# TensorE: the tail path behind the test, the later stages written into both paths, and loads ahead of SyncE's jump

### What does this kernel compute?

```python
x = x + _L0_xattn_ref(_layernorm(x), ctx, mask, norm_w, wq, wk, wv, wo, wg)
x = x + _L0_ffn_ref(_layernorm(x), ...)

# _L0_xattn_ref
x = rmsnorm(hidden_states, norm_w)
q = (x @ wq.T).reshape(B, L, NH, HD)
k = (memory_tokens @ wk.T).reshape(B, M, NH, HD)
v = (memory_tokens @ wv.T).reshape(B, M, NH, HD)
attn = jnp.einsum('blhd,bmhd->bhlm', q, k) * scale
attn = jnp.where(memory_mask[:, None, None, :], attn, -jnp.inf)
attn = jnp.nan_to_num(jax.nn.softmax(attn, axis=-1), nan=0.0)
out = jnp.einsum('bhlm,bmhd->blhd', attn, v).reshape(B, L, C) @ wo.T
return jax.nn.sigmoid(x @ wg.T) * out

# _L0_ffn_ref
thought = x_norm[:, -1, :] @ agg_w + agg_b
for _ in range(K_STEPS):
    t = jax.nn.gelu(layer_norm(thought) @ d1_w + d1_b, approximate=False)
    thought = thought + (t @ d2_w + d2_b)
broadcast = (thought @ bc_w + bc_b)[:, None, :]
return layer_norm(x + jax.nn.sigmoid(x @ gate_w + gate_b) * broadcast)
```

### Which lines change?

On SyncE the tail path's context, the small tables `vecs` and `ident`, the first four batches of x, `wq` and `pick` are issued ahead of the test, in that order; the full path loads its own context over the tail's once that has landed. On TensorE the test is turned round, so that the tail path stands right behind it, and all that came after both paths (thought steps, output) becomes a function that is written into both.

```diff
             load_w("wk", wk)
+            load_ctx(tail, 0)
+            sp.dma_start(vecs[:, :, :], a["vecs"]).then_inc(vecs_loaded, 16)
+            sp.dma_start(ident[:, :], a["ident"]).then_inc(ident_loaded, 16)
+            for b in range(GB):
+                load_x(b, 1, x_first_loaded[b])
+            load_w("wq", a_raw)
+            sp.dma_start(pick[:, :], a["pick"]).then_inc(pick_loaded, 16)
 
             def attend(geo):
-                load_ctx(geo, 0)
-                for b in range(GB):
-                    load_x(b, 1, x_first_loaded[b])
-                sp.dma_start(ident[:, :], a["ident"]).then_inc(ident_loaded, 16)
-                load_w("wq", a_raw)
-                sp.dma_start(vecs[:, :, :], a["vecs"]).then_inc(vecs_loaded, 16)
-                sp.dma_start(pick[:, :], a["pick"]).then_inc(pick_loaded, 16)
+                if geo.full:
+                    sp.wait_ge(ctx_loaded, 16)
+                    load_ctx(geo, 0)
                 load_mask_row(geo)
                 load_rest(geo)
...
-                        [(w_loaded["wk"], 16), (ctx_loaded, 16 * i + 16)], first, last, bank)
+                        [(w_loaded["wk"], 16), (ctx_loaded, 16 * (i + (2 if geo.full else 1)))], first, last, bank)
...
-            branch(pe, tail_part, full_part)
-            pe.wait_ge(filled, 2)
+            def steps_and_output():
+                pe.wait_ge(filled, 2)
...
+                each_out(pe, back)
+
+            pe.wait_ge(flag_set, 1)
+            seen = pe.value_load(flag[0:1, 0:1], min_val=0, max_val=1)
+            with pe.If(seen < 1):
+                tail_part()
+                steps_and_output()
+            with pe.Else():
+                full_part()
+                steps_and_output()
```

More of the change, by code:

```diff
@@ L862, in turn_thought, with gate_products, add_parts, think @@
-            def turn_thought(i):
-                wait_apart("pe", pe, th_normed, i + 1)
-                for k in range(KD):
-                    t = pe.transpose(ps_pt[:, 1, k * B:(k + 1) * B], th_norm[:, k * P:(k + 1) * P], ident[0:B, 0:B])
-                t.then_inc(tht_done, 1)
[L869 to L883, removed]
+            def steps_and_output():
+                pe.wait_ge(filled, 2)
+                parts_of_gate = 3 * KD
+                def gate_products(n, first, count):
+                    for i in range(first, first + count):
+                        m, j = divmod(i, parts_of_gate)
+                        if j == 0:
+                            pe.wait_ge(kept["fg"], KD * n + m - 1)
+                            pe.wait_ge(tr2_used, GB * n + GB)
+                        lhs, rhs = in_parts(fg_h, fg_l, *x2_parts(n), m)[j]
+                        mm = pe.matmul(ps_mm[m % 2][:, 0:GL], lhs, rhs, start=(j == 0), stop=(j == parts_of_gate - 1))
+                        if j == parts_of_gate - 1:
+                            mm.then_inc(done["fg"], 1)
+                def turn_thought(i):
+                    wait_apart("pe", pe, th_normed, i + 1)
+                    for k in range(KD):
+                        t = pe.transpose(ps_pt[:, 1, k * B:(k + 1) * B], th_norm[:, k * P:(k + 1) * P], ident[0:B, 0:B])
+                    t.then_inc(tht_done, 1)
+                def add_parts(i):
+                    pe.wait_ge(down_kept, i + 1)
+                    pe.matmul(ps_pv[0:B, :], pick[:, :], parts, start=True, stop=True).then_inc(th_ready, 1)
+                def think(s):
+                    n, half = 2 + s // 2, s % 2
+                    turn_thought(s + 1)
+                    if half == 0:
+                        turn_x2(n, 0)
+                    else:
+                        gate_products(n, 17, 4)
+                    pe.wait_ge(tht_ready, s + 2)
+                    for k in range(KD):
+                        for j in range(FJ):
+                            mm = pe.matmul(ps_s[32 * j:32 * j + 32, 0, :], th_t[:, k, :], d1[:, k, j * D:(j + 1) * D],
+                                           start=(k == 0), stop=(k == KD - 1))
+                    mm.then_inc(up_done, 1)
+                    if half == 0:
+                        turn_x2(n, 1)
+                    else:
+                        gate_products(n, 21, 2)
+                    for h in range(2):
+                        pe.wait_ge(up_kept, 2 * s + h + 1)
+                        if h:
+                            pe.wait_ge(th_kept, s + 1)
+                        for i in range(2):
+                            t = pe.transpose(hid_bank[h][:, i * P:(i + 1) * P],
+                                             hid[:, (2 * h + i) * P:(2 * h + i + 1) * P], ident[:, :])
+                        t.then_inc(upt_done, 1)
+                    if half == 0:
+                        turn_x2(n, 2)
+                    else:
+                        gate_products(n, 23, 3)
+                    pe.wait_ge(w_loaded["d2"], 32)
+                    for i in range(KD):
+                        pe.wait_ge(hid_ready, 2 * s + i // 2 + 1)
+                        for j in range(FJ):
+                            mm = pe.matmul(ps_s[32 * j:32 * j + 32, 1, :], hid_t[:, KD * i + j, :], d2[:, KD * j + i, :],
+                                           start=(i == 0), stop=(i == KD - 1))
+                    mm.then_inc(down_done, 1)
+                    if half == 0:
+                        turn_x2(n, 3)
+                    else:
+                        gate_products(n, 26, 4)
+                    add_parts(s + 1)
+                    if half == 0:
+                        gate_products(n, 0, 17)
+                    else:
+                        gate_products(n, 30, 18 if n == 2 else 6)
+                bank_use.update({0: ("fg", KD - 1), 1: ("fg", KD)})
+                pe.wait_ge(kept["o"], KD * NG)
+                gate(1, 0)
+                gate(1, 1)
+                turn_thought(0)
+                gate(1, 2, 0, 4)
+                pe.wait_ge(w_loaded["agg"], 16)
+                pe.wait_ge(row_loaded, 16 * 2)
+                pe.wait_ge(bias_row_loaded, 32)
+                pe.wait_ge(hid_zeroed, 3)
+                pe.wait_ge(tht_ready, 1)
+                for k in range(KD):
+                    mm = pe.matmul(ps_s[32 * k:32 * k + 32, 1, :], th_t[:, k, :], agg[:, k, :], start=True, stop=True)
+                mm.then_inc(down_done, 1)
+                gate(1, 2, 4, 9)
+                add_parts(0)
+                gate(1, 2, 9)
+                gate(1, 3)
+                pe.wait_ge(w_loaded["d1"], 32)
+                for s in range(STEPS):
+                    think(s)
+                pe.wait_ge(th_kept, STEPS + 1)
+                for k in range(KD):
+                    t = pe.transpose(ps_pt[:, 1, k * B:(k + 1) * B], thought[:, k * P:(k + 1) * P], ident[0:B, 0:B])
+                t.then_inc(tht_done, 1)
+                gate_products(3, 36, 3)
+                pe.wait_ge(w_loaded["bc"], 16)
+                pe.wait_ge(tht_ready, STEPS + 2)
@@ L884, in think @@
                 for k in range(KD):
-                    for j in range(FJ):
-                        mm = pe.matmul(ps_s[32 * j:32 * j + 32, 0, :], th_t[:, k, :], d1[:, k, j * D:(j + 1) * D],
-                                       start=(k == 0), stop=(k == KD - 1))
+                    mm = pe.matmul(ps_s[32 * k:32 * k + 32, 0, :], th_t[:, k, :], bc[:, k, :], start=True, stop=True)
                 mm.then_inc(up_done, 1)
[L889 to L974, removed]
@@ L976, in _, with back @@
-            each_out(pe, back)
+                gate_products(3, 39, 4)
+                pe.wait_ge(up_kept, 2 * STEPS + 1)
+                for m in range(KD):
+                    mm = pe.matmul(ps_pv[:, m * B:(m + 1) * B], hid[:, m * P:(m + 1) * P], pick[:, :], start=True,
+                                   stop=True)
+                mm.then_inc(bc_done, 1)
+                gate_products(3, 43, 5)
+                def back(g, s):
+                    i = GB * g + s
+                    pe.wait_ge(lifted, i + 1)
+                    if not is_first(g):
+                        pe.wait_ge(out_ready, i - GB + 1)
+                    for k in range(KD):
+                        t = pe.transpose(back_bank[s][0:L, k * P:(k + 1) * P], lift[:, s, k, :], ident[:, :])
+                    t.then_inc(back_done, 1)
```

### What does the profiler show before the change?

The page is one execution under the profiler, slowest core; times in us unless marked ns, Lnnn a source line. Parts: engine busy times, 40 slices in busy tenths (PEclk is TensorE's granted clock), DMA queues, the critical chain, the costliest instruction groups (busy, mean ns, idle before and its releaser), DMA issues.

```text
span 400.1 us, 7907 instructions
## 1 busy us (share of the span) xinstructions
PE 354.2 (89%) x2975; PEld 276.3 (69%) x2976; DVE 265.3 (66%) x522; ACT 179.2 (45%) x384; POOL 116.2 (29%) x123
## 2 busy tenths in 40 slices
PE   1999989999999999999999999799999999984541
PEld 0687877789788799789689888699755365342320
DVE  1767888308898346899453988865367456138996
ACT  1375555631654432564441456721141122139892
POOL 1220623162424030434130243802000100008784
PEclk9999999999999999999999999999999999996555
DMA  6965040000020000020000011193750000101333
GB/s 220 336 160 123 4 180 2 1 2 2 2 75 0 2 1 0 0 74 0 0 0 2 2 56 52 28 393 116 309 219 2 2 0 2 41 2 42 87 98 103
DMA packets 6850, 27.36 MB, mean 68 GB/s; under 512 B 1190, under 2 KB 1318, under 8 KB 5278
## 3 DMA queue, kind: packets, MB, share of 16 engines
q1 hardware_dynamic: 6814, 26.90, 19.9%
HBM read 23.58 MB, written 3.28 MB: 67 GB/s over the span
## 4 chain that ended last, share of the span: by engine, by line
PE 59%; DVE 16%; ACT 13%; issue 8%; POOL 3%; DVEq 0%; DMA 0%; ACTq 0%; POOLq 0%
PE ps_mm L487 34%; PE ps_mm L858 5%; PE ps_heads L910 4%; PE ps_heads L886 3%; PE ps_heads L621 3%; DVE kv_arena L1487 3%; DVE probs_t L1485 2%; ACT c_arena L1320 2%; DVE probs_t L1495 2%; ACT kv_arena L1088 2%; ACT kv_arena L1045 2%; PE ps_pv L635 2%; ACT kv_arena L1079 2%; DVE kv_arena L1841 2%; PE ps_heads L607 1%
## 5 line engine op out<-in xcount | busy, mean ns | idle before, releaser
L1902 POOL TENSOR_TENSOR kv_arena<-kv_arena,probs_t 100x720 f32<-100x720 f32 x32 | 45.6, 1427 | 76.8 <-DVE probs_t L1500 75.6
L1079 ACT ACTIVATE kv_arena<-kv_arena 100x720 f32<-100x720 f32 x32 | 25.6, 801 | 62.1 <-DVE kv_arena L1487 62.1
L487 PE MATMUL ps_mm<-c_arena,wkv_arena 128*128 128x360 f32 x128 | 43.1, 475 | 0.0
L1870 POOL TENSOR_TENSOR ctx_l<-c_arena,ctx_h 128x384 fp32r<-128x384 f32 (+5 forms) x24 | 16.0, 696 | 56.4 <-ACT ctx_h L1056 56.4
L1495 DVE TENSOR_REDUCE probs_t<-kv_arena 100x8 f32<-100x720 f32 x32 | 28.7, 896 | 4.0 <-ACT kv_arena L1079 4.0
L1485 DVE TENSOR_REDUCE probs_t<-ps_heads 100x8 f32<-100x720 f32 x32 | 28.9, 902 | 3.7 <-PE ps_heads L607 3.6
L487 PEld LDWEIGHTS ps_mm<-c_arena,wkv_arena 128*128 128x128 f32 x128 | 23.1, 192 | 11.1 <-issue 1.3
L1487 DVE TENSOR_TENSOR kv_arena<-ps_heads,probs_t 100x720 f32<-100x720 f32 x32 | 29.0, 908 | 1.1
L1508 DVE SCALAR_TENSOR_TENSOR t_arena<-t_arena,ps_mm 128x400 f32<-128x400 f32 x16 | 9.1, 570 | 30.2 <-PE ps_mm L487 30.2
L621 PE MATMUL ps_heads<-ident,kv_arena 100*90 100x100 f32 x256 | 27.4, 249 | 0.8 <-DVE kv_arena L1487 0.4
L1088 ACT ACTIVATE kv_arena<-ps_heads 90x800 f32<-90x800 f32 x32 | 26.6, 830 | 3.0 <-PE ps_heads L621 2.9
(11 more groups left out here) (197 smaller groups left out, 865.4 us busy)
## 6 DMA issues: line engine op xcount, KB each, us to landing
w_arena<-in_d SPq DMA_DIRECT2D x2, 2048.0 KB, 8.0
kv_arena<-in_d SPq DMA_DIRECT2D x2, 2048.0 KB, 11.2
out<-kv_arena SPq DMA_DIRECT2D x16, 200.0 KB
c_arena<-in_ctx_tail SPq DMA_DIRECT2D x4, 720.0 KB, 5.0
x<-in_x SPq DMA_DIRECT2D x1, 2400.0 KB
wkv_arena<-in_wk SPq DMA_DIRECT2D x1, 1024.0 KB, 5.2
a_arena<-in_wq SPq DMA_DIRECT2D x1, 1024.0 KB, 9.9
stage<-in_wv SPq DMA_DIRECT2D x1, 1024.0 KB, 9.9
```

The lines of the kernel that those rows point to most:

```text
L487: mm = pe.matmul(ps_mm[bank][0:rows, 0:cols], lhs, rhs, start=(n == 0), stop=(n == len(mats) - 1))
L1079: act.activation(w, w, ACT.Exp, scale=SCALE).then_inc(raised, 1)
L1870: s = pool.tensor_tensor(low, raw, high.bitcast(F32), ALU.subtract)
L1902: pool.tensor_tensor(w, w, inv, ALU.mult).then_inc(divided, 1)
```

### How long did it take before?

| what | value |
| --- | --- |
| time, median of 3 runs | 402.28 us (401.84 to 402.5) |
| the profiled execution's own time | 401.86 us |
| its span | 400.1 us |
| TensorE matmul busy | 354.2 us (89%) |
| TensorE weight load busy | 276.3 us (69%) |
| VectorE busy | 265.3 us (66%) |
| ScalarE busy | 179.2 us (45%) |
| GpSimd busy | 116.2 us (29%) |
| DMA, loads and stores, share of 16 engines | 19.9% |

### What was expected?

The prediction took the kernel as bound by TensorE almost everywhere; 0.8 us from loads and 0.2 us from vecs bring the query products 1.0 us earlier: 402.3 - 1.0 = 401.3 us, 8 in 10 between 399.6 and 403.0.

### Faster or slower?

New time over old: 0.9971, so close to no change.

| | before | changed |
| --- | --- | --- |
| median time | 402.56 us (401.63 to 404.03, 18 runs) | 401.33 us (400.88 to 402.87, 18 runs) |
| profiled execution: time, span | 401.86 us, 400.1 us | 401.53 us, 399.6 us |
| matmul busy | 354.2 us | 357.0 us |

The ratio is 0.9971, with a 95% interval of 0.9961 to 0.998: faster by 1.2 us.

A forecast was written before the change was run, and what follows sets the result against it.

The forecast's parts named there:

- TensorE's 5.5 us from the flag to its first matmul was mostly the jump: At the start: most of 5.5 us was the jump to far code; falling straight through, heating starts near 4.5 us.
- the loads would give about 0.8 us: Load queues between wk and the context: filling the 1.5 us dip to 183 GB/s brings all later loads about 0.8 us earlier.
- 0.2 us by moving the small table vecs ahead of x: Split of wq, ahead of the query products: with vecs loaded before the x rows, another 0.2 us can go.
- everything behind would follow by 1.0 us: From the query products to the end: they start about 1.0 us earlier and everything behind moves with them.
- the way to a slower result: Key products: heating ends 2 us too early, first sixteen (5.22 us) take up to twice as long, 405 us; slower 0.15.
- writing the steps and the output twice puts no work on the path: Thought steps and output, after both paths: writing them into each adds no work on the path taken.

### Why was the prediction right in its time, and where its sum was not?

**The main cause.** The forecast was 401.3 us; 401.33 us was measured, against 402.56 us before. The change makes the kernel faster because TensorE's query products start earlier: its key products, which come ahead of them, start earlier, and the loads that they need land earlier; the 377 us behind the start of the query products are the same in every trace (376.9 to 377.3 us) unless a jump is put there. In the changed kernel the key products started at 8.83 us, in three traces of the kernel before at 10.9 to 11.4 us; the query products at 22.61 us against 23.04, 24.21 and 24.63 us. It takes both parts of the change. With the loads ahead of SyncE's jump alone, the kernel took 404.6 us, 2 us more than before, as TensorE's own jump then fetched its code behind those loads and heating began 1.7 us later. With TensorE's part alone (its test turned round, the later stages in both paths, the loads left behind SyncE's jump) it took 402.3 us, no gain, with single times from 400.8 to 403.7 us.

**That TensorE's 5.5 us from the flag to its first matmul was mostly the jump** held: without it, it was 1.06 us. The 5.5 us was a little too long, because five of six heating matmuls are on record and the first weight load stood at 8.54 us: 5.1 us. That the jump's price depends on what the queues carry was not foreseen; a jump cost a hole of 2.4 us in the middle of the kernel, and behind the early loads there were 7.0 us from the flag to the first weight load.

**That the loads would give about 0.8 us, by filling a fall of the load rate to 183 GB/s between wk and the context, and 0.2 us by moving the small table vecs ahead of x** came out at 0.82 us in all, not 1.0: wq landed 0.5 us earlier (17.6 us against 18.1), and as the wait on vecs was gone, the split of wq started 0.82 us earlier (17.59 against 18.41).

**That everything behind would follow by 1.0 us** is the step that failed. Between the first trace of the kernel before and that of the changed one, the query products and the end followed by 0.43 us. The sixteen key products, 5.22 us in that trace of the kernel before, took 7.17 us: TensorE stood idle 1.83 us after heating, and the first seven ran at half rate, until the granted clock rose to the upper level at 13.04 us. The prediction had named that as the way to a slower result; it came, and took 1.95 us from a start that had gained 2.25 us, not the 5.2 us that it allowed for. (Its 405 us for that case also took off the 1.0 us gained at the query products, besides the 1.6 us earlier start; on the path through the key products only the start counts, 402.3 + 5.2 - 1.6 = 405.9 us.) With twelve heating matmuls instead of six, which left no idle time, the clock rose at 8.96 us, the key products took 5.00 us and the query products started at 22.15 us in place of 22.61. There they waited for the split of wq, whose load had landed at 17.48 us, so between these traces the slow products cost 0.46 us and no more.

**That the total still came out at 401.3 us** is luck: a second misreading had the opposite sign. The sum took the first trace of the kernel before for the usual case. Two more traces of it had key products of 6.24 and 6.67 us and spans of 401.1 and 401.8 us, against 400.1 us; in the slower one the split of wq also waited for vecs until 19.99 us. So in two of three traces the kernel before paid for slow key products as well. The first trace's execution took 401.86 us, 0.70 us less than the median of its kernel, and that of the changed kernel 401.53 us, 0.20 us more than its median, so the medians differ by 1.23 us where these two executions differ by 0.33.

**That writing the steps and the output twice puts no work on the path** held, and it spares some: written once, behind a jump over the full path, the kernel took 403.7 us, with a hole of 2.40 us at that place.

When the clock rises in one execution, and so how many key products run at half rate (none to seven in these traces), was not settled. The idle time behind heating is not the whole of it: four or five were slow in three traces without such idle time, two of the kernel before and one with the loads alone. Nor is it settled why the context took 5.0 us to land with TensorE's part alone and 6.2 to 6.7 us in three traces of the kernel before, though both issued it alike.

### What carries over to other kernels?

A jump of an engine into code that is not yet fetched costs a transfer: here a hole of 2.4 us with quiet queues, and 5 to 7 us from the test to the first work behind a megabyte of loads or more, against 1.05 us without the jump. So the path that is really taken should stand right behind its test, and loads should not be put ahead of a jump that stays. When an engine's start is moved forward, move its data with it: here neither half alone gained anything. Heating that reaches up to the data was worth 0.46 us in one trace, which the medians do not resolve (401.02 us against 401.33). Trace the reference more than once before summing terms of a microsecond: one execution can differ from the median by more than the change.

### What did the runs show of the hardware?

- The lower rate of TensorE does not show in the row of the granted clock, which reads 1.00 from 3 to 23 us in all eight traces, as the clock's record has no entry for the lower level there: its first entry is the upper level, from 8.96 us (twelve heating matmuls) to 15.45 us (the loads alone). It shows in the spacing: heating matmuls of 512 columns 0.43 us apart (1.2 GHz), key products 0.60 us apart and then 0.30. The Trainium skill, page "TensorE: Matmul & The Clock Gate", section "Part 1: The HAM clock gate", says that the array runs at 1.2 GHz after idling and at 2.4 GHz once it has been kept busy; the spacings agree with the two levels.
- Heating did not make the full rate certain. Six matmuls that led straight into the key products left all of these but the first at the full rate in one trace of the kernel before; in two more of it, and in the one with the loads alone, the first four or five ran at half rate. With twelve matmuls none did, in one trace. With an idle time of 1.45 to 2.35 us behind six, the first five to seven did, in three traces.
- Loads ahead of a jump slow it. The same jump of TensorE brought its first weight load 5.0 to 5.4 us after the flag in three traces with two loads issued ahead of SyncE's test, and 7.0 us after it in one with eleven. From the start of TensorE's code packet to that weight load it was 2.4 to 3.2 us in all four, so the loads moved the fetch and not what follows it.
